# From the fifth batch on, h is transposed by VectorE blocks and sixteen transfers in place of TensorE

**Profile.** The page is one execution under the profiler, slowest core; times in us unless marked ns, Lnnn a source line. Parts: engine busy times, 40 slices in busy tenths (PEclk is TensorE's granted clock), DMA queues, the critical chain, the costliest instruction groups (busy, mean ns, idle before and its releaser), DMA issues.

```text
span 341.9 us, 11029 instructions; the slowest of 8 cores (340.4 to 341.9 us)
## 1 busy us (share of the span) xinstructions
PE 334.7 (98%) x4575; PEld 307.1 (90%) x4575; DVE 240.3 (70%) x693; ACT 221.9 (65%) x582; POOL 181.7 (53%) x216
## 2 busy tenths in 40 slices
PE   8989999999999999999999999999999999999996
PEld 8889999999889889999889988998989998999885
DVE  3787878788679665886469757586668764668663
ACT  3677878677877476674766667574766756775440
POOL 2173856666497427373284733665254642875441
DMA  7948600000001030001200021000100001000103
GB/s 176 268 142 177 229 3 2 2 2 4 2 2 33 2 126 2 2 3 60 67 2 3 2 85 40 2 2 3 64 2 2 2 14 52 3 2 2 61 2 123
DMA packets 10953, 15.12 MB, mean 44 GB/s; under 512 B 652, under 2 KB 5272, under 8 KB 10904
## 3 DMA queue, kind: packets, MB, share of 16 engines
q1 hardware_dynamic: 10744, 13.90, 13.1%
q0 software_dynamic: 160, 0.52, 1.1%
HBM read 10.23 MB, written 4.19 MB: 42 GB/s over the span
## 4 chain that ended last, share of the span: by engine, by line
PE 84%; DMA 3%; SPq 3%; DVE 3%; POOL 2%; issue 2%; ACT 2%; POOLq 0%; DVEq 0%; ACTq 0%
PE dense L873 35%; PE dense L817 23%; PE probT L978 9%; PE score L959 7%; PE probT L941 4%; DMA xr<-x 3%; SPq L252 2%; PE dense L1100 2%; PE score L1100 1%; PE score L925 1%; PE dense L1117 1%; POOL prob L380 1%; SPq L262 1%; PE score L873 0%; PE score L796 0%
## 5 line engine op out<-in xcount | busy, mean ns | idle before, releaser
L380 POOL TENSOR_TENSOR prob<-prob,rtotal 128x512 f32<-128x512 f32 x64 | 65.8, 1039 | 68.1 <-DVE rtotal L638 68.1
L521 ACT ACTIVATE prob<-logit,low 128x256 f32<-128x256 f32 x128 | 64.3, 504 | 26.7 <-DVE low L690 24.7
L817 PE MATMUL dense<-hT_hi,wq_hi 64*128 64x256 f32 x208 | 58.1, 279 | 0.8 <-DVE wq_lo L574 0.7
L817 PE MATMUL dense<-hT_hi,wk_hi 64*128 64x256 f32 x208 | 58.1, 279 | 0.0
L817 PE MATMUL dense<-hT_hi,wq_lo 64*128 64x256 f32 x208 | 57.7, 277 | 0.0
L817 PE MATMUL dense<-hT_hi,wk_lo 64*128 64x256 f32 x208 | 57.7, 277 | 0.0
L817 PE MATMUL dense<-hT_lo,wq_hi 64*128 64x256 f32 x208 | 57.6, 277 | 0.0
L817 PE MATMUL dense<-hT_lo,wk_hi 64*128 64x256 f32 x208 | 57.6, 277 | 0.0
L656 DVE SCALAR_TENSOR_TENSOR omain<-probT,bias_cols,orest 64x256 f32<-64x256 f32 x64 | 30.6, 478 | 35.2 <-ACT orest L465 34.1
L343 POOL TENSOR_TENSOR oT_lo<-omain,oT_hi 128x256 fp32r<-128x256 f32 x32 | 23.6, 738 | 58.4 <-ACT oT_hi L469 58.4
L690 DVE CUSTOM_DVE_ANT_0 logit<-score,mask 128x256 f32<-128x256 f32 x128 | 48.6, 418 | 6.2 <-PE score L959 6.2
(11 more groups left out here) (198 smaller groups left out, 1086.2 us busy)
## 6 DMA issues: line engine op xcount, KB each, us to landing
xr<-x SPq DMA_DIRECT2D x7, 512.0 KB, 3.5
out<-xr SPq DMA_DIRECT2D x7, 512.0 KB, 2.9
stage<-L_gnn_Wq SPq DMA_DIRECT2D x4, 256.0 KB, 5.9
stage<-L_gnn_Wk SPq DMA_DIRECT2D x4, 256.0 KB, 6.2
xr<-L_gnn_Wv SPq DMA_DIRECT2D x2, 512.0 KB, 7.9
stage<-L_gnn_Wo SPq DMA_DIRECT2D x4, 256.0 KB, 4.0
stage<-L_gnn_weight SPq DMA_DIRECT2D x4, 256.0 KB, 8.7
xr<-x SPq DMA_DIRECT2D x2, 256.0 KB, 2.9
```

The source lines that it names most:

```text
L380: pool.tensor_tensor(prob[:, e, :, :], prob[:, e, :, :], rtotal[:, e * NT:(e + 1) * NT].unsqueeze(2).to_broadcast((P, NT, N)), ALU.mult).t ...
L521: act.activation(prob[:, e, t, :], logit[:, e, t, :], ACT.Exp, bias=low[:, k:k + 1], scale=-1.0, accum_out=total[:, k:k + 1]).then_inc(exp ...
L817: mm = pe.matmul(accs[part][:, 0:N], (wq, wk)[part][s][own, k, cols(c)], hT_of(n // PAIRS)[m][own, k, :], start=(phase == 0 and k == 0 and ...
```

**Old kernel.**

- median of 3 runs: 344.03 us (343.26 to 377.56)
- the profiled execution: time: 343.74 us
- its span on the slowest core: 341.9 us (cores 340.4 to 341.9)
- granted TensorE clock, all cores: 1.000
- TensorE matmul busy: 334.7 us (98%)
- VectorE / ScalarE / GpSimd busy: 240.3 / 221.9 / 181.7 us (70 / 65 / 53%)
- chain that ended last, share of TensorE: 84%
- DMA: 10953 packets, 15.12 MB, 652 of them under 512 B

**Reference program.**

```python
h = relu(layernorm(x))
q, k, v = h @ Wq + bq, h @ Wk + bk, h @ Wv + bv          # 8 heads of 64
a = softmax(q @ k.T / 8 + (1 - adj) * -1e9)              # per head, 256 x 256
x = x + (a @ v) @ Wo + bo
h = relu(layernorm(x))
x = x + (adj @ h) @ W1 + b1
```

**Patch.** Batches 0 to 3 of a core are left as they are. For batch n from 4 to 7, VectorE normalises one tile of 128 tokens at the end of step c = 2 and the other at the end of step c = 3 of batch n - 2, and behind each it transposes the tile within 32 by 32 blocks into a new buffer, h_blocks. When both tiles are there, the SP queue issues sixteen transfers from SBUF to SBUF, each from 32 partitions to 32 partitions, of 8 runs of 32 floats (128 bytes) a partition, so 256 runs a transfer. They land in the memory of h, now read as h_turned. In step c = 1 of batch n - 1, ScalarE and VectorE make hT_hi and hT_lo from h_turned in SBUF and not from the score banks; ScalarE first waits for all sixteen transfers and for q and k of the step. TensorE's sixteen transposes, and its wait for the drained score banks in step c = 2, are gone for these batches. The store of a finished batch and the load of a later one, in step c = 0, follow the sixteen transfers in the SP queue's order.

```diff
@@ -105,6 +105,10 @@
         xr = sb("xr", [P, RING, NT, D])
         adjn = xr[:, RING - 1, 0, :].rearrange("p (t m) -> p t m", t=NT)
         h = sb("h", [P, NT, D])
+
+        QUAD = 32
+        h_blocks = sb("h_blocks", [P, DC, NT, P])
+        h_turned = h[:, :, :].rearrange("p t d -> p (t d)").rearrange("p (k n) -> p k n", n=N)
         hT = split_pair("hT", [P, DC, N])
 
         K_HI, K_LO, Q_HI, Q_LO = range(4)
@@ -197,6 +201,9 @@
         stats2, mv2_ready, rs2_ready, z_ready, xb_ready = (sem(n) for n in ("stats2", "mv2_ready", "rs2_ready", "z_ready", "xb_ready"))
         h_first_ready, nm1_ready, nm2_ready = sem("h_first_ready"), sem("nm1_ready"), sem("nm2_ready")
         h2_hi_done, h2_ready = sem("h2_hi_done"), sem("h2_ready")
+        h_blocks_ready, h_turned_ready = sem("h_blocks_ready"), sem("h_turned_ready")
+        FIRST_BY_BLOCKS = 4
+        QUADS = P // QUAD
 
         def f32(ap):
             return ap.bitcast(F32)
@@ -282,6 +289,15 @@
                 sp.wait_ge(drained["w1"], b * NT + NT)
                 sp.dma_start(out[b].rearrange("(t p) d -> p t d", p=P), xr[:, b % RING, :, :]).then_inc(x_stored[b % RING], 16)
 
+            def turn_blocks(n):
+
+                sp.wait_ge(h_blocks_ready, (n - FIRST_BY_BLOCKS + 1) * NT)
+                for a in range(QUADS):
+                    for q in range(QUADS):
+                        source = h_blocks[a * QUAD:(a + 1) * QUAD, :, :, q * QUAD:(q + 1) * QUAD].rearrange("p k t j -> p (k t) j")
+                        to = h_turned[q * QUAD:(q + 1) * QUAD, :, :].rearrange("p k (t m) -> p (k t) m", t=NT)[:, :, a * QUAD:(a + 1) * QUAD]
+                        sp.dma_start(to, source).then_inc(h_turned_ready, 16)
+
             load_w_after("wo", "wq")
             load_w_after("w1", "wk")
             load_x(3)
@@ -292,6 +308,8 @@
                     sp.wait_ge(mask_ready, 1)
                     sp.wait_ge(filled["adj"], 2)
                     load_x(RING - 1)
+                if c == 3 and FIRST_BY_BLOCKS <= i + 2 < NB:
+                    turn_blocks(i + 2)
                 if c == 0 and i >= 3:
                     store_out(i - 3)
                 if c == 0 and i >= 3 and i - 3 + RING < NB:
@@ -427,7 +445,12 @@
 
             def hi_of(kind, n, part):
                 acc = banks_of(kind, n)[part]
-                act.wait_ge(filled[kind], filled_count(kind, n, part))
+                if kind == "ht" and n >= FIRST_BY_BLOCKS:
+                    act.wait_ge(h_turned_ready, (n - FIRST_BY_BLOCKS + 1) * QUADS * QUADS * 16)
+
+                    act.wait_ge(filled["qk"], count_of(n * PAIRS - 1, 1))
+                else:
+                    act.wait_ge(filled[kind], filled_count(kind, n, part))
                 if kind == "qk":
                     c, ring = n % PAIRS, n % 2
                     if n >= 2:
@@ -442,6 +465,8 @@
                     act.activation(v[:, n % 2, part, :, 0, :], acc[:, :].rearrange("p (h d) -> p h d", h=H), ACT.Copy).then_inc(hi_done[kind], 1)
                 elif kind == "ht" and n == 0:
                     act.activation(flat(hT[0][:, chunks_of(part), :]), acc[:, :], ACT.Relu).then_inc(hi_done[kind], 1)
+                elif kind == "ht" and n >= FIRST_BY_BLOCKS:
+                    act.activation(hT[0][:, chunks_of(part), :], h_turned[:, chunks_of(part), :], ACT.Relu).then_inc(hi_done[kind], 1)
                 elif kind == "ht":
                     act.activation(tokens_from(hT_of(n)[0], part), turned(acc[:, :]), ACT.Relu).then_inc(hi_done[kind], 1)
                 elif kind == "adj":
@@ -596,6 +621,16 @@
                 for t in range(NT):
                     dve.tensor_scalar(dst[:, t, :], src[:, t, :], mv[:, t, 0:1], rs[:, t:t + 1],
                                       ALU.subtract, ALU.mult).then_inc(done, 1)
+
+            def turn_tokens(n, t):
+                dve.wait_ge(rs1_ready, (n + 1) * NT)
+                dve.tensor_scalar(h[:, t, :], xr[:, n % RING, t, :], mv1[:, t, 0:1], rs1[:, t:t + 1],
+                                  ALU.subtract, ALU.mult).then_inc(h_ready, 1)
+                if n > FIRST_BY_BLOCKS:
+
+                    dve.wait_ge(h_turned_ready, (n - FIRST_BY_BLOCKS) * QUADS * QUADS * 16)
+                dve.wait_ge(h_ready, n * NT + t + 1)
+                dve.transpose(h_blocks[:, :, t, :], h[:, t, :].rearrange("p (k m) -> p k m", k=DC)).then_inc(h_blocks_ready, 1)
 
             def drain(kind, n, part):
                 acc = banks_of(kind, n)[part]
@@ -618,6 +653,8 @@
                        f32(v[:, n % 2, part, :, 0, :]), drained[kind])
                 elif kind == "ht" and n == 0:
                     lo(flat(hT[1][:, chunks_of(part), :]), acc[:, :], flat(f32(hT[0][:, chunks_of(part), :])), drained[kind], op0=ALU.max)
+                elif kind == "ht" and n >= FIRST_BY_BLOCKS:
+                    lo(hT[1][:, chunks_of(part), :], h_turned[:, chunks_of(part), :], f32(hT[0][:, chunks_of(part), :]), drained[kind], op0=ALU.max)
                 elif kind == "ht":
                     lo(tokens_from(hT_of(n)[1], part), turned(acc[:, :]), f32(tokens_from(hT_of(n)[0], part)), drained[kind], op0=ALU.max)
                 elif kind == "adj":
@@ -738,7 +775,9 @@
                     drain_both("y", NB - 3)
                 if 1 <= g and g + 2 <= LAST:
                     drain_both("qk", g + 2)
-                if c == 0 and 1 <= i and i + 1 < NB:
+                if c in (2, 3) and FIRST_BY_BLOCKS <= i + 2 < NB:
+                    turn_tokens(i + 2, c - 2)
+                if c == 0 and 1 <= i and i + 1 < FIRST_BY_BLOCKS:
                     normalise(h, xr[:, (i + 1) % RING, :, :], mv1, rs1, rs1_ready, h_ready, i + 1)
                 if g == LAST:
                     normalise(z, xr[:, (i - 1) % RING, :, :], mv2, rs2, rs2_ready, z_ready, i - 1)
@@ -946,7 +985,7 @@
                 pe.wait_ge(drained["qk"], count_of(g, 1))
                 if g >= 1:
                     pe.wait_ge(logit_ready, g * 2 * NT)
-                if g % PAIRS == 2 and g // PAIRS + 1 < NB:
+                if g % PAIRS == 2 and g // PAIRS + 1 < FIRST_BY_BLOCKS:
 
                     pe.wait_ge(drained["ht"], count_of(g // PAIRS + 1, 1))
                 if g == 3:
@@ -1051,7 +1090,7 @@
                 if g == 2:
                     turn_adj()
                 qk_phase(g + 2, 1, ALL_K[1:])
-                if c == 1 and i + 1 < NB:
+                if c == 1 and i + 1 < FIRST_BY_BLOCKS:
 
                     turn_h(i + 1)
                 product_phase(g, 1)
```

**Predicted.** TensorE was taken to bound the kernel where the change acts, busy for 98% of the span. The sum was 344.0 - 1.9 = 342.1 us, with nothing added for VectorE or transfers; predicted 342.2 us, range 340.9 to 347.5.

**After the run.** Slower: a run takes 0.67% more time than it did.

The changed kernel takes 345.45 us (median; 345.36 to 346.54), the kernel before 343.5 us beside it. The ratio is 1.0067, with a 95% interval of 1.0055 to 1.0079: slower by 0.7%, where 342.2 us was forecast, a gain of 0.5%.

What follows compares the result with a forecast made beforehand.

Steps and rivals of the forecast that it cites:

- taking its transposes away: On TensorE, dropping sixteen transposes per batch gains 0.47 us in each of four batches, 1.9 us in all.
- VectorE's added work: Two block transposes per batch on VectorE, estimated at 0.5 us each, fall where it waits soon after; counted as nothing.
- The transfers land in time: On the DMA queue, sixteen transfers take 17 us of 20.6 us available, at 67 ns a packet; some 3 us spare.
- The strongest way to a slower kernel: Transfer packets at about 100 ns: 25.6 us, 5 to 6 us late per batch, about 366 us; >2% slower: 0.18.

**Why the prediction was wrong.**

**TensorE bounds the kernel there, and taking its transposes away gains 0.47 us in each of four batches.** Right, and the term is a little small: the changed kernel gains 0.55 us a batch, 2.2 us in all.

**VectorE's added work falls in places where it waits soon after, so it was counted as nothing.** This is the step that failed, and it is the cause of the slowdown. The first tile's normalise and block transpose come at the end of the third step, and yT_lo, which TensorE's W1 product waits for, is VectorE's next instruction. VectorE had 0.62 us of idle time before it. One tile's normalise at 0.54 us and a block transpose, taken for 0.5 and measured at 0.71, already fill it twice. I counted only the block transposes as added there, left the moved normalise out, and didn't set the sum against the gap. What I didn't see at all is that moving the normalise puts it beside GpSimd's addition into xr: it takes 1.5 us instead of 0.54, and in all four batches it ends 0.28 to 0.29 us after that addition, as if held until then. The trace of the kernel before had one normalise of 1.00 us beside a GpSimd instruction, which could have warned me. So yT_lo starts 1.52 us later. TensorE stands idle for 0.84 us, restarts with a first pair of matmuls that takes 0.1 us more, and loses 1.1 to 1.2 us of progress in each of the four batches, 4.5 us in all. The balance by the traces is 4.5 - 2.2 = 2.3 us. The medians differ by 2.0 us (345.45 against 343.5), and the ratio of 1.0067 is 2.3 us.

That the collision is the main cause is shown: with GpSimd's addition moved a little later and nothing else changed, the normalise took 0.54 us, yT_lo started 0.95 us earlier, the loss fell from 1.1 to 0.2 us a batch, and the kernel took 341.73 us, 0.9958 of the kernel before, where the changed kernel stood at 1.0067. The same move in the kernel before, where nothing collides, gave 343.01 against 343.0 us. The Trainium skill's page "SBUF — State Buffer", section "Who interferes with whom", has a lock that one of VectorE and GpSimd holds for a whole instruction while the other blocks, and names tensor_scalar, as the normalise is, among the VectorE instructions that can take it in a mode that uses two ports. The traces agree with such a lock: the stretched normalise ended about 0.3 us after GpSimd's instruction each time, and a GpSimd addition begun during the normalise took 1.48 us instead of 1.29. They don't show the mode.

**The block transpose counts too.** With the normalise alone moved, without block transposes and transfers, the kernel took 343.59 us, ratio 1.0018: the collision by itself costs little. It was also weaker there, as in three of the four batches the normalise began 0.4 us behind the addition and took 1.18 us, not 1.5. With the block transpose and no collision, 0.17 to 0.21 us a batch is lost, 0.7 us in all; less the 2.2 us gained that is 1.5 us below the kernel before, as its ratio of 0.9958 says. Both together overrun what TensorE can spare, and each further tenth is paid in full. Over the four cases of the traces, yT_lo later by 0.39, 0.57, 0.82 and 1.52 us cost 0, 0.2, 0.45 and 1.1 us, so about 0.4 us are free. A run with all of the change and only the block transpose put elsewhere wasn't made.

**The transfers land in time.** Right, but for a poor reason and with the wrong size. I took 67 ns for a packet from transfers of 1.3 KB and came to 17 us for 256 packets an engine, with some 3 us to spare. The packets that the change adds took about 14 ns each (the queue's share of 16 engines' time rose from 13.1% to 17.5% for 17408 more packets). On the slowest core the sixteen took 10.84 us to issue in the last batch, the last one landed 1.4 us after that, and they were 5 to 6 us early; 2.9 us was the least on any core. The queue's issue set the pace, at a median of 0.6 us each, and not the packets. With all of them left out the ratio to the kernel before was 1.0068, against 1.0067 with them. The Trainium skill's page "DMA: Bandwidth & Descriptors", section "Why small descriptors are slow (HBM only)", has transfers between SBUF and SBUF as free of the penalty that short runs pay at HBM. No run here sets transfers to HBM in runs as short beside these, so none shows that comparison.

**The strongest way to a slower kernel was late transfers.** It was the wrong one. I looked for the risk in what was new and not in what was moved.

**What to carry to other kernels.**

Before an instruction is moved on VectorE, look at what GpSimd does at the new place: a normalise from SBUF to SBUF was held there for the rest of GpSimd's instruction (0.54 us became 1.5), so its duration at the old place isn't its price. Compare the sum of what is added with the idle time of that place alone, and with the slack of whoever waits next; "the engine is busy 70%" says nothing about it. When such a collision is the trouble, reordering the engine that is off the critical path can be free, as here: the same move in the kernel before changed its time by nothing (343.01 against 343.0 us).

**What the runs showed of the hardware.**

- A normalise of 128x512 float32 from SBUF to SBUF took 0.54 us with GpSimd idle. Beside a GpSimd instruction that had just begun it took 1.49 (an addition of 1.29 us), 1.18 (the same, begun 0.4 us before) and 0.94 (a subtraction of 0.74 us, in the fourth step, that shares no tile with it). In each of these cases it ended 0.28 to 0.3 us after GpSimd's instruction. A GpSimd addition that began while the normalise was under way took 1.48 us.
- The block transpose of 128x512 float32 took 0.71 us both with GpSimd's addition under way and without it; VectorE's instructions that read PSUM (yT_lo at 1.25 to 1.29 for two) weren't stretched either. hT_lo, once it read h_turned in SBUF, took 1.79 us for its two halves beside GpSimd's other addition, against 1.29 when it read PSUM in the kernel before; TensorE didn't wait for it.
- Sixteen transfers of 32 KB in 128-byte runs, between partitions of SBUF, held the SP queue for 10.8 to 11.8 us on the slowest core, and their packets added only 4.4 points to the queue's share of DMA time (17.5% against 13.1%) for 2.6 times as many packets, about 14 ns for each one added.
